# A fused recurrent mixer and int8 feed-forward kernel: a new order of the POOL slot, row scales by DVE alone, and a redistributed fill

### What does this kernel compute?

```python
# x: (8, 2048, 512) float32; Wv, Wr, Wo, rhs: (512, 512)
xn = (x - mean(x)) / sqrt(var(x) + 1e-5)                # per row
d = exp(-exp(time_decay))
state[t] = xn[t] + state[t-1] * d;  prev[t] = state[t-1]  # scan over the 2048 positions
v_in = xn * mix_v + prev * (1 - mix_v)
r_in = xn * mix_r + prev * (1 - mix_r)
s = sigmoid(r_in @ Wr.T) * ((v_in @ Wv.T) @ Wo.T)
lhs_scale = max(absmax(xn, row), 1e-12) / 127
rhs_scale = max(absmax(rhs, column), 1e-12) / 127
F = (round(xn / lhs_scale) @ round(rhs / rhs_scale)) * lhs_scale * rhs_scale   # int8 values
out = x + s * F * sigmoid(F)
```

### What does the change do?

In POOL's slot the addition to `x_sb` (and with it the signal on which the output is stored) is moved from the end of the slot of its tile to the next slot, between that slot's two gate products; `row_roots` moves ahead of the lower halves of the split. The row scales are no longer made by ACT: DVE takes the reciprocal of the row maximum and multiplies it by 127, and the factor 1/127 goes into `rscale`. In DVE's slot the row sums come first, and the row moments stand between the scan and the mixes. In the fill, POOL normalises rows 4 to 7 and rounds `rhs` in four pieces; ACT and DVE no longer do. ACT normalises rows 8 and 9 in the first slot, behind its other work there. Left out of the diff: declarations, the fill's removed `normalise` and `row_scales` calls of ACT, and waits that follow from the above.

```diff
@@ -286,7 +287,7 @@
                 if g == 2:
-                    sp.wait_ge(wq_ready, 1)
+                    sp.wait_ge(wq_ready, HC)
                 if g >= 4:
@@ -548,13 +549,6 @@
-            def row_scales(u, r):
-                ja, ga, gs = (r + 6) % GT, ((r + 6) // GT) % 2, ((r + 6) // GT) % GS
-                if ja % 2 == 1:
-                    wait(act, amax_done, u + 7)
-                    act.activation(lscale[:, gs, ja - 1:ja + 1], amax[:, ga, ja - 1:ja + 1], ACT.Copy,
-                                   scale=1.0 / INT8_MAX).then_inc(lscale_done, 1)
-
             def rhs_magnitudes():
@@ -586,17 +580,18 @@
                     integers(u, r)
-                if live(u, 10):
+                first = isinstance(u, int) and u == -1
+                if live(u, 10) and not first:
                     normalise(u, r)
                 if live(u, 1):
                     receptance(u, r)
                 if live(u, 5):
                     upper_r(u, r)
                     upper_v(u, r)
+                for v, q in split_tiles(u, r) if first else []:
+                    normalise(v, q)
                 for v, q in split_tiles(u, r):
                     split_upper(v, q)
-                if live(u, 6):
-                    row_scales(u, r)
                 if live(u, 4):
@@ -627,33 +620,28 @@
                 scale_rows(*of(0, 4))
-                normalise(*of(5, 10))
                 upper_wvo(0)
                 upper_v(*of(1, 5))
                 upper_r(*of(1, 5))
                 mix_x_r(*of(2, 5))
                 scale_rows(*of(1, 4))
                 mix_x_v(*of(2, 5))
-                row_scales(*of(3, 6))
                 act.wait_ge(inverse_spread, 1)
                 act.copy(rinv[:, :], R_ps[:, :]).then_inc(rinv_ready, 1)
                 upper_wvo(1)
-                normalise(*of(6, 10))
                 upper_wr(3)
                 mix_x_r(*of(3, 5))
                 mix_x_v(*of(3, 5))
                 upper_r(*of(2, 5))
                 integers(*of(0, 2))
-                normalise(*of(7, 10))
                 upper_wvo(2)
                 upper_r(*of(3, 5))
                 upper_v(*of(2, 5))
                 scale_rows(*of(2, 4))
                 upper_v(*of(3, 5))
                 act.wait_ge(scale_spread, 1)
-                act.copy(rscale[:, :], F_ps[:, :]).then_inc(rscale_ready, 1)
+                act.activation(rscale[:, :], F_ps[:, :], ACT.Copy, scale=1.0 / INT8_MAX).then_inc(rscale_ready, 1)
                 upper_wvo(3)
-                normalise(*of(8, 10))
@@ -772,15 +761,25 @@
                 ja, ga = (r + 6) % GT, ((r + 6) // GT) % 2
-                wait(dve, xn_done, u + 7)
+                if isinstance(u, int) and GT <= u + 6 < 2 * GT:
+                    dve.wait_ge(xn_pooled, u + 7 - GT)
+                else:
+                    wait(dve, xn_done, u + 7 if isinstance(u, int) and u + 6 < GT else u + 7 - GT)
                 dve.tensor_reduce(amax[:, ga, ja:ja + 1], xn[:, ga * GT + ja, :], AX_X, ALU.max,
                                   apply_absolute_value=True).then_inc(amax_done, 1)
             def row_inverses(u, r):
+                ja, ga, gs = (r + 6) % GT, ((r + 6) // GT) % 2, ((r + 6) // GT) % GS
+                if ja % 2 == 1:
+                    wait(dve, amax_done, u + 7)
+                    dve.reciprocal(arec[:, gs, ja - 1:ja + 1], amax[:, ga, ja - 1:ja + 1]).then_inc(arec_done, 1)
+
+            def row_steps(u, r):
                 ja, gs = (r + 6) % GT, ((r + 6) // GT) % GS
                 if ja % 2 == 1:
-                    wait(dve, lscale_done, pairs(u, r, 6) + 1)
-                    dve.reciprocal(linv[:, gs, ja - 1:ja + 1], lscale[:, gs, ja - 1:ja + 1]).then_inc(linv_done, 1)
+                    wait(dve, arec_done, pairs(u, r, 6) + 1)
+                    dve.tensor_tensor(linv[:, gs, ja - 1:ja + 1], arec[:, gs, ja - 1:ja + 1], steps_127[:, ja - 1:ja + 1],
+                                      ALU.mult).then_inc(linv_done, 1)
@@ -789,7 +788,7 @@
                 F_bank = XT_ps[0] if ending(u) else F_ps
-                dve.scalar_tensor_tensor(out=f1[:, r % 2, :], in0=F_bank[:, :], scalar=lscale[:, (r // GT) % GS, r % GT:r % GT + 1],
+                dve.scalar_tensor_tensor(out=f1[:, r % 2, :], in0=F_bank[:, :], scalar=amax[:, (r // GT) % 2, r % GT:r % GT + 1],
                                          in1=rscale[:, :], op0=ALU.mult, op1=ALU.mult).then_inc(f1_done, 1)
@@ -817,21 +816,21 @@
             def slot(u, r):
+                if live(u, 12):
+                    row_sums(u, r)
                 if live(u, 0) and not ending(u):
                     product_back(u, r)
                 if closing(u):
                     product_back(u + 1, r + 1)
                 if live(u, 12):
-                    row_sums(u, r)
+                    wait(dve, bn_part, u + 13)
                 if live(u, 5):
                     scan(u, r)
                 if live(u, 12):
-                    wait(dve, bn_part, u + 13)
+                    row_moments(u, r)
                 if live(u, 5):
                     mix_r_in(u, r)
                     mix_v_in(u, r)
-                if live(u, 12):
-                    row_moments(u, r)
                 if isinstance(u, int) and u == 2:
@@ -841,10 +840,12 @@
                     lower_half_v(u, r)
+                if live(u, 6):
+                    row_inverses(u, r)
                 if live(u, 1) and not closing(u):
                     gate_v(u, r)
                 if live(u, 6):
-                    row_inverses(u, r)
+                    row_steps(u, r)
                 if ending(u):
@@ -903,14 +905,13 @@
                 row_inverses(*of(3, 6))
+                row_steps(*of(3, 6))
                 mix_r_in(*of(3, 5))
                 row_sums(*of(9, 12))
                 row_moments(*of(8, 12))
                 row_moments(*of(9, 12))
                 mix_v_in(*of(3, 5))
                 lower_wvo(2)
-                dve.wait_ge(rhs_scaled, HC)
-                dve.tensor_scalar(wq[:, :, :], rhs_in[:, :, :], MAGIC, MAGIC, ALU.add, ALU.subtract).then_inc(wq_ready, 1)
                 lower_wvo(3)
@@ -974,34 +975,53 @@
+            def add_rows(u, r):
+                wait(pool, prod_done, u + 1)
+                pool.tensor_tensor(x_sb[:, r % RING, :], x_sb[:, r % RING, :], sf[:, r % 2, :], ALU.add).then_inc(out_done, 1)
+
             def slot(u, r):
-
+                factors = live(u, 12) and (r + 12) % 2 == 1
                 if live(u, 0) and not ending(u):
                     wait(pool, sf_done, u + 1)
                     pool.tensor_tensor(sf[:, r % 2, :], sf[:, r % 2, :], f1[:, r % 2, :], ALU.mult).then_inc(silu_done, 1)
+                if not isinstance(u, int) or u > 0:
+                    add_rows(u - 1, r - 1)
                 if live(u, 0) and not ending(u):
                     wait(pool, p2_done, u + 1)
                     wait(pool, silu_done, u + 1)
                     pool.tensor_tensor(sf[:, r % 2, :], sf[:, r % 2, :], p2[:, r % 2, :], ALU.mult).then_inc(prod_done, 1)
+                if factors:
+                    row_variances(u, r)
                 if live(u, 5):
                     lower_r(u, r)
-                if live(u, 12) and (r + 12) % 2 == 1:
-                    row_variances(u, r)
+                if factors:
+                    row_roots(u, r)
                 for v, q in split_tiles(u, r):
+                    if isinstance(u, int) and u < 0:
+                        pool.wait_ge(xn_done, v + 11 - GT)
                     split_lower(v, q)
-                if live(u, 12) and (r + 12) % 2 == 1:
-                    row_roots(u, r)
-                if live(u, 0) and not ending(u):
-                    wait(pool, prod_done, u + 1)
-                    pool.tensor_tensor(x_sb[:, r % RING, :], x_sb[:, r % RING, :], sf[:, r % 2, :], ALU.add).then_inc(out_done, 1)
-                if live(u, 12) and (r + 12) % 2 == 1:
+                if factors:
                     row_shifts(u, r)
+
+            def normalise(t):
+                j, g = t % GT, t // GT
+                pool.wait_ge(rstd_done, t // 2 + 1)
+                pool.tensor_scalar(xn[:, t, 0:H], x_sb[:, t, :], rstd[:, g, j:j + 1], nmr[:, g, j:j + 1],
+                                   ALU.mult, ALU.add).then_inc(xn_pooled, 1)
+
+            def round_columns(c):
+                pool.wait_ge(rhs_scaled, c + 1)
+                pool.tensor_scalar(wq[:, c, :], rhs_in[:, c, :], MAGIC, MAGIC, ALU.add, ALU.subtract).then_inc(wq_ready, 1)
             def fill():
                 row_factors(*of(1, 12))
                 row_factors(*of(3, 12))
                 row_factors(*of(5, 12))
+                normalise(4)
+                normalise(5)
                 row_factors(*of(7, 12))
+                normalise(6)
+                normalise(7)
                 lower_r(*of(0, 5))
@@ -1013,8 +1033,12 @@
                 lower_r(*of(3, 5))
+                round_columns(0)
+                round_columns(1)
```

(23 more changed lines are left out.)

### What did one profiled run look like?

The page is one execution under the profiler, slowest core; times in us unless marked ns, Lnnn a source line. Parts: engine busy times, 40 slices in busy tenths (PEclk is TensorE's granted clock), DMA queues, the critical chain, the costliest instruction groups (busy, mean ns, idle before and its releaser), DMA issues.

```text
span 831.8 us, 14504 instructions
## 1 busy us (share of the span) xinstructions
PE 808.6 (97%) x3709; PEld 366.2 (44%) x3709; DVE 779.2 (94%) x1258; ACT 779.0 (94%) x1360; POOL 760.6 (91%) x900
## 2 busy tenths in 40 slices
PE   3999999999999999999999999999999999999998
PEld 3544444444444444444444444444444444444444
DVE  7989999999999999999999999999999999999973
ACT  6989999999999999999999999999999999999862
POOL 2669999999999999999999999999999999999885
PEclk9999999999999999999999999999999999999999
DMA  9247877877777777767777777777777777776421
GB/s 323 70 116 187 177 198 191 188 194 194 196 189 194 196 189 195 197 184 198 200 194 190 189 202 186 199 197 192 191 191 201 188 196 194 188 191 159 127 72 56
DMA packets 252802, 151.34 MB, mean 182 GB/s; under 512 B 202460, under 2 KB 202728, under 8 KB 252776
## 3 DMA queue, kind: packets, MB, share of 16 engines
q1 hardware_dynamic: 252752, 151.05, 68.5%
q10 hardware_dynamic: 24, 0.01, 0.0%
HBM read 37.75 MB, written 65.01 MB: 124 GB/s over the span
## 4 chain that ended last, share of the span: by engine, by line
POOL 54%; DMA 15%; issue 14%; PE 10%; ACT 5%; SPq 1%; DVE 1%; POOLq 1%; ACTq 0%; DVEq 0%
POOL gate L981 14%; POOL gate L985 12%; POOL r_lo L935 11%; DMA xT<-split_rows 8%; DMA split_rows<-halves 6%; POOL x_sb L996 6%; POOL halves L975 4%; POOL rstd L957 4%; ACT gate L573 1%; PE R_ps L427 1%; PE R_ps L429 1%; PE R_ps L428 1%; PE VO_ps L429 1%; PE F_ps L441 1%; PE VO_ps L428 1%
## 5 line engine op out<-in xcount | busy, mean ns | idle before, releaser
L427 PE MATMUL R_ps<-wr_hi,r_hi 128*128 128x512 f16 x512 | 194.0, 379 | 5.4 <-ACT gate L577 2.4
L429 PE MATMUL R_ps<-wr_hi,r_lo 128*128 128x512 f16 x512 | 194.0, 379 | 0.0
L428 PE MATMUL R_ps<-wr_lo,r_hi 128*128 128x512 f16 x512 | 194.0, 379 | 0.0
L427 PE MATMUL VO_ps<-wvo_hi,v_hi 128*128 128x512 f16 x512 | 193.6, 378 | 0.3 <-DVE gate L816 0.2
L428 PE MATMUL VO_ps<-wvo_lo,v_hi 128*128 128x512 f16 x512 | 193.6, 378 | 0.0
L429 PE MATMUL VO_ps<-wvo_hi,v_lo 128*128 128x512 f16 x512 | 193.6, 378 | 0.0
L985 POOL TENSOR_TENSOR gate<-gate 128x512 f32<-128x512 f32 x127 | 162.0, 1276 | 18.2
L981 POOL TENSOR_TENSOR gate<-gate 128x512 f32<-128x512 f32 x127 | 161.9, 1275 | 16.9 <-ACT gate L573 15.9
L996 POOL TENSOR_TENSOR x_sb<-x_sb,gate 128x512 f32<-128x512 f32 x127 | 162.0, 1275 | 0.3
L736 DVE TENSOR_TENSOR_SCAN state<-XT,state,xT 128x512 f32<-128x512 f32 x120 | 153.4, 1279 | 6.1 <-ACT W L521 5.6
L935 POOL TENSOR_TENSOR r_lo<-r,r_hi 128x512 f16<-128x512 f32 x128 | 148.7, 1161 | 9.8 <-ACT r_hi L526 9.8
(11 more groups left out here) (130 smaller groups left out, 1241.3 us busy)
## 6 DMA issues: line engine op xcount, KB each, us to landing
x_sb<-in_L_attn_x_dram SPq DMA_DIRECT2D x128, 256.0 KB, 2.8
out_dram<-x_sb SPq DMA_DIRECT2D x127, 256.0 KB, 2.5
split_rows<-halves SPq DMA_DIRECT2D x120, 256.0 KB, 2.2
yT<-y SPq DMA_TRANSPOSE x128, 2.4
xT<-split_rows SPq DMA_TRANSPOSE x120, 3.3
gate<-in_L_attn_Wo_dram SPq DMA_DIRECT2D x1, 1024.0 KB, 8.1
state<-in_L_attn_Wv_dram SPq DMA_DIRECT2D x1, 1024.0 KB, 10.6
gate<-in_L_attn_Wr_dram SPq DMA_DIRECT2D x1, 1024.0 KB, 12.7
```

What stands on the lines that cost most here:

```text
L427: pe.matmul(bank[:, out], hi[:, g, c, cols], w_hi[:, c, out], start=(c == 0), stop=False)
L428: pe.matmul(bank[:, out], hi[:, g, c, cols], w_lo[:, c, out], start=False, stop=False)
L429: last = pe.matmul(bank[:, out], lo[:, g, c, cols], w_hi[:, c, out], start=False, stop=(c == HC - 1))
```

### How long did it take before?

| what | value |
| --- | --- |
| median time of 3 runs | 833.96 us |
| time of the profiled execution | 833.85 us, span 831.8 us |
| busy share of the span | PE 97%, DVE 94%, ACT 94%, POOL 91% |
| mean granted TensorE clock | 0.998 |
| first product R at | 40.90 us |
| PE idle ahead of the second product R, at 49.33 us | 1.56 us, released by ACT L577 |
| chain that ended last, share of the span | POOL 54%, DMA 15%, issue 14%, PE 10%, ACT 5% |
| of it: xT transposes, stores of halves | 8%, 6% |

### What was predicted before the run?

No single engine was taken to bound the kernel, but a chain of waits, mostly POOL, through the DMA once per group; groups of 25.8 to 26.7 us for 24.4 add 41 to 68 us, less 1 in the fill: 888 us (860 to 904).

### What happened to the run time?

The edit cost 14.9% of the run time.

| | us |
| --- | --- |
| before, median of 4 runs | 833.3 (832.04 to 835.18) |
| changed, median of 4 runs | 957.8 (957.27 to 958.4) |
| ratio, 95% interval | 1.1492 (1.1468 to 1.1517) |
| profiled execution, span | 956.6 |

What follows compares the result with a forecast made beforehand.

Steps and rivals of the forecast that it cites:

- the step between POOL and ACT through the DMA sets the pace: Between 60 and 800 us, once per four-slot group, the waits leave POOL for the DMA: 12.27 us, forecast 14.0 to 14.9.
- The 11.8: The group's other two slots, 12.17 us before, were forecast to shrink only to ACT's work, about 11.8 us.
- work ahead of the halves on POOL costs 1.75 us there, and the queue another 0.5 to 0.9: DMA stretch: addition and roots, less the gap, add 1.75 us; transposes queued behind the output store add 0.5 to 0.9.
- the first term: POOL work ahead of the last halves: addition 1.23 us and roots 0.71 us, less the gap of about 0.15: 1.75 us.
- the lower end of 14.0 us: Low end of the DMA stretch for two slots, forecast at 14.0 to 14.9 us where it was 12.27.
- The change frees all engines a little ... ACT and DVE lose less: Every slot: POOL loses a dependency gap of about 0.15 us, ACT and DVE lose less.
- the parts' costs add up: Whole kernel: longer groups, 25.8 to 26.7 us for 24.4, add 41 to 68 us over 29 to 30 groups; fill gains 1.
- the fill gains 1 us: In the fill, PE's 1.56 us wait ahead of the second product mostly goes; POOL's rounding may return part; 1 us gained.

### Why was the prediction right or wrong?

The main cause of the 124.5 us is POOL's new order: with POOL's slot alone put back the changed kernel took 848.78 us, 109 us less, and with POOL's new order alone the kernel before took 898.15 us, 65.7 us more than the 832.46 beside it. The moved addition ends in the next slot; the output store waits for it, the load of x that reuses the tile's place waits for the store's landing, and the halves and their transposes stand behind both in one in-order queue. ACT then starts each group of four slots late: in the changed kernel it waits 65.7 us for the transposes between 100 and 800 us, in the kernel before 4.8. The second cause is two edits in DVE's slot, which the prediction put at nothing: with both put back and POOL's new order kept, the changed kernel took 905.14 us, 53 us less.

**That the step between POOL and ACT through the DMA sets the pace: right for POOL's order.** The prediction read it from one group's chain and gave 14.0 to 14.9 us for that half of a group with the new order. In the kernel with POOL's new order alone one group shows 14.94 us, and 11.87 us for the other half (11.8 forecast). The 11.8 is partly luck: it was taken from ACT's busy time, 196.48 us of 200, but that share of 12.2 us is 12.0.

**That work ahead of the halves on POOL costs 1.75 us there, and the queue another 0.5 to 0.9: right in its sum, wrong in its parts.** By its own lengths the first term is 1.79 (1.23 and 0.71 less 0.15), and the lower end of 14.0 us leaves the queue out. With POOL's new order but the roots put back behind the halves the kernel took 904.38 us, with the halves copied some 3 us earlier 906.89; neither is faster than 898.15. The late addition holds the queue. That it does so by the output store's place alone is also not so: with those stores issued from ACT's queue it took 907.06 us, since the load of x still waited for their landing. The addition is the part of POOL's order that costs: the kernel with the roots put back differs from the kernel before only in the addition's place and in that of one product of 0.2 us, and it took 904.38 us beside 832.79, 71.6 more. How the cost passes through the queue is read from the timelines: no run took the load's wait away.

**"The change frees all engines a little ... ACT and DVE lose less": wrong, and this is the step that failed.** The prediction took the half of a group without the DMA to be bounded by ACT's own work at 11.8 us, and put DVE's new order at nothing. In the changed kernel that half took 12.8 us and the DMA half 15.8 to 16.3. Two edits of DVE's slot made a chain around DVE and ACT of 6.16 and 6.93 us for a slot in turn. First, the row sums (0.60 us) now stand ahead of f1, DVE's scaling of the product F, for which ACT's sigmoid and then POOL wait: with f1 ahead again the kernel took 927.63 us, 30 less. Second, the row scales' new product `linv` of 128x2 elements, between the gate product and f1 in every second slot, takes 0.90 us at the median, where a reciprocal of that size takes 0.15: with the row scales back on ACT it took 914.96 us, 43 less. With both put back it took 905.14 us, 53 less, which is within 7 us of the kernel with POOL's new order alone. The prediction did not ask who waits for f1. The row moments, which also moved in DVE's slot, were not put back in any run.

**That the parts' costs add up: wrong.** The prediction's total is POOL's order and the fill, each priced by itself. POOL's order costs 66 us alone, and the rest of the change 16 us alone (848.78 against 832.46, of which the later start of PE's second product R, at 55.73 us in place of 49.33, is 6.4), 82 together; the change costs 124.5. The addition now lies behind the next slot's gate product, which waits for the sigmoid, which waits for f1: what delays f1 delays the addition, the store, the load and the transposes, as the chain of waits of the changed kernel shows. And POOL's order stretches the `linv` product: its median is 0.24 us with POOL's slot put back and 0.90 in the changed kernel.

**That the fill gains 1 us: wrong in sign.** PE's second product R starts at 53.22 us where it started at 49.33. The old wait of 1.56 us ahead of it is gone, as forecast, but POOL rounds `rhs` in four pieces of 1.93 us, and PE waits 2.88 us for the last; DVE had done all four in 2.22 us. That is 1.3 us of the 3.9. The other 2.6 us are there at the first product R already (43.46 us, 40.90 before): PE's granted clock was 0.85 and then 0.81 between 30 and 40 us, where it was 1.00 before, and PE waited for DVE 0.79 us ahead of one transpose and 1.41 us ahead of another, where it had waited 0.9 in all; these were not separated. With the DVE parts put back the second product R starts at 53.39 us, with POOL's order alone (old fill) at 47.49: the fill can account for the few us between 70 and 66.

POOL's rounding in the changed kernel, in the view of groups by line (busy us, mean ns of one, idle before), PE's wait for it, and the tile `linv` there (durations in ns, min/median/max):

```profile
L1014 POOL TENSOR_SCALAR wq<-xT 128x512 bf16<-128x512 f32 x4 | 7.7, 1931 | 0.0
```

```profile
51.91 1.04 PE L442 MATMUL F_ps<-wq,qT 128*128 128x512 bf16 x4 [2.88 <-POOL wq L1014]
```

```profile
L781 DVE TENSOR_TENSOR linv<-arec,steps x64: 149/900/975, 26.5 to 921.0; 128x2 f32<-128x2 f32 x64
```

### What carries over to other kernels?

Before moving a piece of work to a later slot, list every command that waits for it, also through an in-order DMA queue: the store, then whatever reuses the stored buffer, then all that stands behind these in the queue. Equal busy time does not settle it; a step that is moved behind another one in the same engine costs nothing only if no other engine waits for it. Where several engines each have 3 to 9% of idle time, two delays on one chain may cost more than the sum of each alone, so try the parts one by one.

### What did the runs show of the hardware?

A product of two operands of 128x2 elements on DVE took 149 to 975 ns in the same kernel. The slow ones end with an instruction of POOL; both engines' timelines of the changed kernel:

```profile
411.30 0.94 DVE L781 TENSOR_TENSOR linv<-arec,steps 128x2 f32<-128x2 f32 x1
```

```profile
411.06 1.15 POOL L936 TENSOR_TENSOR r_lo<-r,r_hi 128x512 f16<-128x512 f32 x1
```

DVE's product ends at 412.24 and POOL's `r_lo` at 412.21. It is so throughout: of the 59 such products between 60 and 900 us of the changed kernel all are longer than 0.3 us, and each ends within 0.1 us of the end of an instruction of POOL; with POOL's slot in its old order 2 of 61 are so long. The Trainium skill, SBUF — State Buffer, section "SBUF: two separate sides", states that VectorE and GpSimd share one pair of SBUF ports as an exclusive lock held for the whole instruction, and that a VectorE instruction with two SBUF inputs takes part in it, against a GpSimd instruction that reads SBUF. The trace agrees: the product reads two SBUF tensors and lasts until POOL's instruction ends, while the reciprocal ahead of it, with one input, takes 141 to 156 ns throughout (141 to 168 ns with the row scales put back).

POOL's rounding with two constants (float32 to bfloat16, 512 columns) took 1.93 us, and its normalisation of the same width with two per-row operands 0.78 us, though both are one TENSOR_SCALAR. What makes the first 2.5 times as long was not tested.
